# Bias products folded on VectorE, first weights loaded in halves, and three first chunks of cells made among the last features

### Which function is being tuned?

```python
h = relu(layernorm(x))
q, k, v = h @ Wq.T + bq, key @ Wk.T + bk, value @ Wv.T + bv
s = (q @ k.T / 64) * adj                      # 4096 x 4096
s = where(abs(s) < 1e-5, -1e9, s)
x = x + (softmax(s) @ v) @ Wm.T + bm
h = relu(layernorm(x))
for each of 8 heads:                          # W[h]: 512 x 64
    Wh = h @ W[h]
    e = leaky_relu((Wh @ a1[h])[:, None] + (Wh @ a2[h])[None, :], 0.2)
    out[h] = elu(softmax(where(adj > 0, e, -9e15)) @ Wh)
x = x + mlp(concat(out))                      # W1..W4, three relus, biases b1..b4
```

### What was edited?

The key-query weights are loaded in two halves each, and the Wk with Wq products run with the contraction tile outermost, so that the first eight need only the first halves. VectorE multiplies the weight tiles by the bias columns and sums the four tiles (`fold`, 12 operations), between its fourth and its fifth low copy; TensorE then sums over the partitions in ten products with ones: nine of one column, one of 512. One semaphore is merged with another in attention.

At the start of graph attention ScalarE makes the first gates after pairs 23, 25 and 28 (before: 25 and 29), VectorE makes three full first cells after products 27, 28 and 30 (before: the cell of chunk 0 and the lower cell of chunk 1, after 29 and 30), and TensorE's first head waits for 30 of the 32 products, its second head for all.

```diff
@@ weight_products, loads
-            for dst, src in ((wk, d["L0_gnn_Wk"]), (wq, d["L0_gnn_Wq"])):
-                sp.dma_start(dst, src.rearrange("(t p) n -> p t n", p=P)).then_inc(loaded_qk, 16)
+            for i in range(2):
+                for dst, src in ((wk, d["L0_gnn_Wk"]), (wq, d["L0_gnn_Wq"])):
+                    sp.dma_start(dst[:, 2 * i:2 * i + 2], src.rearrange("(t p) n -> p t n", p=P)[:, 2 * i:2 * i + 2]).then_inc(loaded_qk[i], 16)
@@ weight_products, TensorE
-            pe.wait_ge(loaded_qk, 32)
-            for a, b, bank in ((wk, wq, 0), (wv, wm, 4)):
-                if bank:
-                    pe.wait_ge(loaded_vm, 96)
+            for o in range(T):
+                if o % 2 == 0:
+                    pe.wait_ge(loaded_qk[o // 2], 32)
                 for e in range(T):
-                    for o in range(T):
-                        last = nc.tensor.matmul(psum[:, bank + e, :], a[:, o, e * P:(e + 1) * P], b[:, o, :],
-                                                start=(o == 0), stop=(o == T - 1))
-                    last.then_inc(product_done, 1)
+                    last = nc.tensor.matmul(psum[:, e, :], wk[:, o, e * P:(e + 1) * P], wq[:, o, :], start=(o == 0), stop=(o == T - 1))
+                    if o == T - 1:
+                        last.then_inc(product_done, 1)
+            pe.wait_ge(loaded_vm, 96)
+            for e in range(T):
+                for o in range(T):
+                    last = nc.tensor.matmul(psum[:, T + e, :], wv[:, o, e * P:(e + 1) * P], wm[:, o, :],
+                                            start=(o == 0), stop=(o == T - 1))
+                last.then_inc(product_done, 1)
 
             pe.wait_ge(product_copied, 2 * T)
-            for w, bias, col in ((wq, bk, 0), (wk, bq, T)):
+            pe.wait_ge(wa_step, 4 * T + 3 * T + 3)
+            for k in range(2):
                 for e in range(T):
-                    for o in range(T):
-                        last = nc.tensor.matmul(psum[:, 5, col + e:col + e + 1], w[:, o, e * P:(e + 1) * P],
-                                                bias[:, o:o + 1], start=(o == 0), stop=(o == T - 1))
-            for o in range(T):
-                last = nc.tensor.matmul(psum[:, 5, 2 * T:2 * T + 1], bk[:, o:o + 1].broadcast_to([P, P]),
-                                        bq[:, o:o + 1], start=(o == 0), stop=(o == T - 1))
-            last.then_inc(product_done, 1)
-            for o in range(T):
-                last = nc.tensor.matmul(psum[:, 7, :], bv[:, o:o + 1].broadcast_to([P, P]), wm[:, o, :],
-                                        start=(o == 0), stop=(o == T - 1))
-            last.then_inc(product_done, 1)
+                    nc.tensor.matmul(psum[:, 5, k * T + e:k * T + e + 1], folded[:, k, e * P:(e + 1) * P], ones, start=True, stop=True)
+            nc.tensor.matmul(psum[:, 5, 2 * T:2 * T + 1], dot.broadcast_to([P, P]), ones, start=True, stop=True).then_inc(product_done, 1)
+            nc.tensor.matmul(psum[:, 7, :], ones.broadcast_to([P, P]), folded[:, 2], start=True, stop=True).then_inc(product_done, 1)
@@ weight_products, VectorE
-            for n in range(2 * T):
+            def low_product(n):
                 dve.wait_ge(high_done, n + 1)
                 dst = keep["wqk" if n < T else "wvm"]
                 nc.vector.scalar_tensor_tensor(out=dst[:, 1, n % T, :], in0=psum[:, n, :], scalar=UP, in1=dst[:, 0, n % T, :],
                                                op0=ALU.mult, op1=ALU.subtract).then_inc(product_copied, 1)
+
+            def fold(k, w, bias, step):
+                nc.vector.tensor_scalar(folded[:, k], w[:, 0], bias[:, 0:1], None, ALU.mult).then_inc(wa_step, 1)
+                for o in range(1, T):
+                    dve.wait_ge(wa_step, step + o)
+                    nc.vector.scalar_tensor_tensor(out=folded[:, k], in0=w[:, o], scalar=bias[:, o:o + 1], in1=folded[:, k],
+                                                   op0=ALU.mult, op1=ALU.add).then_inc(wa_step, 1)
+
+            for n in range(T):
+                low_product(n)
+            dve.wait_ge(loaded_vm, 96)
+            for i in range(2):
+                dve.wait_ge(loaded_qk[i], 32)
+            step = 4 * T
+            for k, (w, bias) in enumerate(((wq, bk), (wk, bq), (wm, bv))):
+                fold(k, w, bias, step)
+                step += T
+            nc.vector.memset(ones, 1.0).then_inc(wa_step, 1)
+            nc.vector.tensor_tensor(dots, bk, bq, ALU.mult).then_inc(wa_step, 1)
+            dve.wait_ge(wa_step, step + 2)
+            nc.vector.tensor_reduce(dot, dots, AX, ALU.add).then_inc(wa_step, 1)
+            for n in range(T, 2 * T):
+                low_product(n)
@@ head_features, ScalarE
-            split(3, 24)
-            made["last_splits"] = lambda after: split(24, 2 * PAIRS, after)
@@ head_features, VectorE
-            split(4, 28)
-            made["last_products"] = lambda after: split(28, 2 * PAIRS, after)
@@ graph_attention, ScalarE
-            EARLY_GATES = (25, 29)
+            EARLY_GATES = (23, 25, 28)
@@ graph_attention, VectorE, in head()
                     combine_step(2 * (c - FIRST))
-                    if c:
+                    if c > (chunks[0] if chunks else 0):
                         above(n - 1, c - 1)
                     combine_step(2 * (c - FIRST) + 1)
@@ graph_attention, VectorE
             def first_cells(u):
-                c = u - (2 * CHUNKS * 2 - 1 - EARLY_CELLS)
-                if 0 <= c < EARLY_CELLS:
+                if u in CELLS_AFTER:
+                    c = CELLS_AFTER.index(u)
                     dve.wait_ge(made["feature_done"], 28)
-                    head(0, START, 0, None, (c, c + 1))
-
-            FIRST, START, EARLY_CELLS = CHUNKS // 2, 0, 2
+                    wait_alone(dve, s_in[0], 16, sems.dve)
+                    if c in BY_DVE:
+                        compare(0, 0, 0, c)
+                    dve.wait_ge(edges_in[c // PIECE], 16)
+                    below(0, 0, 0, c)
+                    above(c, c)
+
+            FIRST, START, CELLS_AFTER = CHUNKS // 2, 0, (27, 28, 30)
+            EARLY_CELLS = len(CELLS_AFTER)
@@ graph_attention, TensorE
             pe.sem_inc(head_step, 14)
             for done, value in made["products"]:
-                pe.wait_ge(done, value)
+                pe.wait_ge(done, value - 2)
             pe.wait_ge(*made["group_columns"])
...
                         for c in range(CHUNKS):
+                            if (gr, b, h, c) == (0, 0, 1, 0):
+                                for done, value in made["products"]:
+                                    pe.wait_ge(done, value)
                             if (gr, b, h) == (0, 0, 0):
                                 for done, value in made["parts"]:
                                     pe.wait_ge(done, 4 * c + 4)
```

More of the change, by code:

```diff
@@ L72, in sem @@
             return sems.new((name))
-        wk, wq, wv, wm, w_all, a_rows, w_a, bm, bq, bk, bv, w_half = views(
-            room, *[(T, 512)] * 4, (T, WIDE), (2, 512), (1, 512), (1, 512), (1, T), (1, T), (1, T), (T, WIDE))
+        wk, wq, wv, wm, w_all, a_rows, w_a, bm, bq, bk, bv, w_half, folded, small = views(
+            room, *[(T, 512)] * 4, (T, WIDE), (2, 512), (1, 512), (1, 512), (1, T), (1, T), (1, T), (T, WIDE), (3, 512), (1, 8))
+        dots, dot, ones = small[:, 0, 0:T], small[:, 0, T:T + 1], small[:, 0, T + 1:T + 2]
         w_a, bm, bq, bk, bv = (x[:, 0] for x in (w_a, bm, bq, bk, bv))
         w_half = w_half.rearrange("p t n -> p (t n)").bitcast(F16).rearrange("p (a t n) -> p a t n", a=2, t=T)
-        loaded_qk, loaded_vm, loaded_heads = sem("loaded_qk"), sem("loaded_vm"), sem("loaded_heads")
+        loaded_qk = [sem(f"loaded_qk{i}") for i in range(2)]
+        loaded_vm, loaded_heads = sem("loaded_vm"), sem("loaded_heads")
         product_done, product_copied = sem("product_done"), sem("product_copied")
@@ L490, in attention @@
         made["heads_in"], made["slots"] = heads_in, slots
-        res_in, ones_in, stored, narrowed = (sem(n) for n in ("res_in", "ones_in", "stored1", "narrowed"))
+        res_in, stored, narrowed = (sem(n) for n in ("res_in", "stored1", "narrowed"))
         adj_in = [sem(f"adj_in{i}") for i in range(2)]
         scored, score_free = sem("scored"), sem("score_free")
-        abs_done, mark_done, pair_done, least_done, least_clear, bound_in = (sem(n) for n in ("abs_s", "mark_s", "pair_s", "least_s", "least_clear", "bound_in"))
+        abs_done, mark_done, pair_done, least_done, least_clear, constants_in = (sem(n) for n in ("abs_s", "mark_s", "pair_s", "least_s", "least_clear", "constants_in"))
         halves_done, top_row, shifted, high_done, weight_done, low_done = (sem(n) for n in ("halves", "top_row", "shifted", "high1", "weight_s", "low1"))
@@ L618, in _ @@
             other_scores(0, 0)
-            pe.wait_ge(ones_in, 1)
+            pe.wait_ge(constants_in, 2)
             for done, value in made["values"]:
@@ L639, in _ @@
```

(14 more changed lines are left out.)

### What does the profiler show before the change?

The page is one execution under the profiler, slowest core; times in us unless marked ns, Lnnn a source line. Parts: engine busy times, 40 slices in busy tenths (PEclk is TensorE's granted clock), DMA queues, the critical chain, the costliest instruction groups (busy, mean ns, idle before and its releaser), DMA issues. The chain is left out here.

```text
span 3069.4 us, 86594 instructions
## 1 busy us (share of the span) xinstructions
PE 3001.8 (98%) x28894; PEld 2373.0 (77%) x28902; DVE 2463.1 (80%) x4418; ACT 2071.6 (67%) x3270; POOL 265.2 (9%) x328
## 2 busy tenths in 40 slices
PE   8999999999999999999989899999999999999998
PEld 4557666666666666666656899999999999999954
DVE  4666888888888888888888988888888888888875
ACT  2553544444544444544465799999999999999765
POOL 0220000000000000000143420000000000000000
PEclk8999999999999999999999999999999999999999
DMA  5443323333333332223341511111124111111144
GB/s 189 169 163 100 76 76 79 76 78 78 86 89 89 89 89 70 80 75 79 76 130 63 178 46 53 54 50 51 53 85 154 50 53 55 52 57 56 55 158 151
DMA packets 206957, 269.24 MB, mean 88 GB/s; under 512 B 13168, under 2 KB 153968, under 8 KB 204400
## 3 DMA queue, kind: packets, MB, share of 16 engines
q1 hardware_dynamic: 197296, 224.93, 22.5%
q0 software_dynamic: 9408, 40.90, 7.7%
HBM read 270.71 MB, written 62.19 MB: 108 GB/s over the span
## 5 line engine op out<-in xcount | busy, mean ns | idle before, releaser
L1758 PE MATMUL psum<-x_parts,h_room 128*128 128x195 bf16 (+1 forms) x16384 | 1169.6, 235 | 15.8 <-DVE h_room L1638 8.5
L1758 PEld LDWEIGHTS psum<-x_parts,h_room 128*128 128x128 fp8e4 x16384 | 1167.2, 98 | 18.2 <-DVE words L1284 7.6
L1582 ACT ACTIVATE h_room<-s_row,gate_d 128x512 int8<-128x512 f32 x1792 | 1100.1, 708 | 49.0 <-DVE h_room L1632 27.8
L1632 DVE TENSOR_TENSOR h_room<-h_room 128x512 int32<-128x512 int32 x512 | 354.2, 692 | 83.8 <-issue 31.4
L577 PE MATMUL psum<-v,prob 128*128 (+1 forms) x1024 | 389.9, 381 | 13.7 <-DVE prob L712 13.4
L799 ACT ACTIVATE weight<-strip 128x512 f32 x256 | 161.3, 630 | 339.7 <-DVE strip L650 335.4
L579 PE MATMUL psum<-v,prob 128*128 (+1 forms) x1024 | 389.9, 381 | 0.0
L578 PE MATMUL psum<-v,prob 128*128 (+1 forms) x1024 | 389.7, 381 | 0.0
L1638 DVE TENSOR_TENSOR h_room<-h_room 128x512 int32<-128x512 int32 x512 | 351.8, 687 | 5.8 <-issue 4.8
L559 PE MATMUL psum<-h_t,g 128*128 128x256 f16 x3072 | 339.5, 273 | 2.4 <-DVEq L637 2.4
L559 PE MATMUL psum<-h_t_odd,g 128*128 128x256 f16 x3072 | 338.0, 273 | 0.0
(11 more groups left out here) (195 smaller groups left out, 2819.1 us busy)
## 6 DMA issues: line engine op xcount, KB each, us to landing
adj<-adjT SPq DMA_DIRECT2D x256, 256.0 KB, 2.6
h_room<-edge_dram SPq DMA_DIRECT2D x64, 512.0 KB, 4.0
edge_dram<-adjT POOLq DMA_DIRECT2D x32, 512.0 KB, 10.9
s_row<-srow_dram SPq DMA_DIRECT2D x64, 256.0 KB, 3.2
key_t<-keyT SPq DMA_DIRECT2D x8, 1024.0 KB, 6.0
x_tile<-x SPq DMA_DIRECT2D x32, 256.0 KB, 2.8
value_t<-valueT SPq DMA_DIRECT2D x8, 1024.0 KB, 5.7
ht_dram<-h_stage SPq DMA_DIRECT2D x16, 512.0 KB, 2.8
```

Source lines behind the costliest of these rows:

```text
L1582: ins = nc.scalar.activation(gate[:, c % RING, a], s_row[:, h % 2], ACT.Sign, scale=1.0, bias=node["gate_d"][:, t:t + 1, gr * GROUP + h])
L1632: nc.vector.tensor_tensor(words_of(lower[:, slot]), words_of(gate[:, slot]), words_of(edges[:, t:t + CHUNK, :]), ALU.bitwise_and).then_inc ...
L1758: return nc.tensor.matmul(psum[:, h % 2 * SUBS + s, cols], stationary, x[:, h, tile].rearrange("p q c -> p (q c)"), start=start, stop=stop ...
```

### How long did it take before?

| | |
|---|---|
| median of 3 runs | 3068.77 us |
| profiled execution | 3071.05 us, span 3069.4 us |
| busy: TensorE, VectorE, ScalarE, GpSimd | 3001.8, 2463.1, 2071.6, 265.2 us |
| mean granted TensorE clock | 0.988 of full speed |
| granted clock from 40 to 54 us, from 54 to 61 us | 0.57, 0.63 |
| granted clock from 1725 to 1765 us | 0.91 |
| chain that ended last | TensorE 40% of the span, line 1758 alone 36% |

### What happened to the run time?

Change in run time: -0.18%.

The kernel takes 3062.36 us, the median of 20 runs (3060.28 to 3064.98); the kernel before, beside it, 3068.29 us (3065.16 to 3071.00). The ratio is 0.9982, 95% interval 0.9975 to 0.9989: 0.18% faster, 5.5 us by the ratio, 5.9 us by the medians. The forecast was 3061.5 us with a range of 3057 to 3066.5. The loops that the new gates and cells are called from now begin at pair 23 on ScalarE and at pair 27 on VectorE.

What follows compares the result with a forecast made beforehand. VectorE was to bound the start of the key products, with TensorE nearly full from there on. Some 9.5 us sooner, less about 2.5 for the restart, gave 7 us; with 0.3 from the early chunks, 3061.5 us, range 3057 to 3066.5.

Steps and rivals of the forecast that it cites:

- the bias products left TensorE's path: Kernel start: ten products replace TensorE's bias products; key products start some 9.5 us sooner, and the stretch gives 7 us.
- VectorE bounds the new start: First key products wait for VectorE, busy with first keys and values until 50.95 us, plus three tiny operations: about 51.5.
- The folds cost nothing: Twelve folds on VectorE, 7 to 8 us, fit where it waits for ScalarE; copies end near 41.5 to 42.
- The restart at half rate: TensorE comes to the first key products nearly idle and runs at half rate, costing about 2.5 us.
- The early cells: Three chunks beside the last features instead of one; next chunk starts near 1757 against 1758.8 us; 0.3 us gained.

### Why was the prediction right, and where a step was off?

**The main cause: the bias products left TensorE's path.** Before, TensorE spent 41.14 to 60.92 us on bias products in many passes, and no key product could start. With them replaced by ten, the first key products begin at 51.48 us, 9.4 us sooner; 7.6 us are left at the second set of key products, 7.3 at the end of the features, and the kernel is 5.5 us faster (ratio 0.9982, 0.9975 to 0.9989). With this stretch changed alone the ratio was 0.9977 (0.9968 to 0.9986), with the early gates and cells alone 1.0004 (0.9995 to 1.0013): the gain is all from here. How large it is, one pair of traces doesn't tell: in the kernel with the early cells alone, which is the kernel before up to pair 23, the second set of key products began at 64.86 us instead of 67.34 and the features ended at 1736.22 instead of 1740.55. Against that trace only 5.1 and 2.9 us are left at these two places. The times give the size.

**VectorE bounds the new start: held.** I put the start of the key products at 51.5 us, from the end of VectorE's work on the first values and three tiny operations; it was 51.48. The ten products took 5.9 us, not the estimated 5, and ended at 48.18, still off the path.

**The folds cost nothing: right in number, not in full.** I expected the twelve multiply-and-add operations on VectorE (the folds) to take 7 to 8 us, to fit where it would wait for ScalarE anyway, and to let it end its copies near 42 us. They took 8.4 us and the copies ended at 42.2. With whole loads the folds are free: the key products begin at 51.12 us with them, at 51.09 without. But I had not weighed that the loads in halves bring TensorE's first products forward by 3 us (6.03 instead of 9.2 us). Without folds the halves bring the start of the key products 4.0 us forward (51.09 to 47.12); with folds TensorE waits 5.74 us for VectorE, where with whole loads it waits 2.69. With whole loads and all else of the change the ratio was 0.9980 (0.9971 to 0.9989), the same: the loads in halves bring nothing in this kernel because the folds use the time.

**The restart at half rate: mechanism right, 1.8 us instead of 2.5.** I expected TensorE to come to the key products nearly idle and to pay 2.5 us for a start at half rate. It took 7.14 us for the first 24 key products, 5.34 for the next. With two more products, which nothing reads, put ahead of them the first took 5.34 as well. In the other four kernels with the ten products, without idle work, the first 24 took 6.72 to 8.12 us, so the price was 1.4 to 2.8 us from trace to trace. The windows of TensorE after (window, length, busy and count, granted clock, DMA share, GB/s):

```profile
40.00:51.00 11.00, 5.91 (x20) 0.50 0.30 96
51.50:60.00 8.50, 8.50 (x62) 0.74 0.40 125
```

The granted clock was 0.50, the lower of its two levels, 1.2 of 2.4 GHz, while TensorE made its ten products, and 0.74 in the mean where the key products begin. The Trainium skill, TensorE: Matmul & The Clock Gate, section "What's actually happening", says that the clock has only these two levels and rises with sustained work; the 7.14 and 5.34 us agree.

**The early cells: the step that failed.** I expected the three early chunks to gain 0.3 us: ScalarE's gates would begin 1 us later than before, and the fourth chunk, which needs them, would still begin 1.8 us sooner (near 1757 instead of 1758.8 us on the clock of the trace before). Counted from the start of VectorE's product 22 (its multiplication of feature pair 22, ahead of everything changed there), the gates began 4.2 us later (35.6 us, before 31.4) and the fourth chunk 1.5 us later (41.5 us, before an estimated 40.0). From the gates to the fourth chunk it was 5.85 us, as I had worked out (5.8), so the miss is all in when the gates begin. TensorE idled 5.58 us ahead of the fourth chunk, where I had put 8. The thirteenth chunk began after 65.8 us in the whole change, and likewise with the weights loaded whole and in both kernels without the folds; before it was 63.1, and 62.9 without the early cells. So the early cells lose 2.7 to 2.9 us up to there in the traces, where I had counted a gain. Behind the thirteenth chunk the trace of before then took 2.1 us more than that of after, at a granted clock of 0.50 from 1784 to 1786 us where after had 1.00; so what is left of the loss at the end differs from trace to trace. By the times alone the loss is not settled: 0.9977 without the early cells and 0.9982 with them have intervals that overlap.

The reason for the late gates, read from the trace: ScalarE begins its row of gates when it has split the last pair, and VectorE brought it that pair late. VectorE began product 27 0.8 us later (14.2 us after product 22, before 13.4), and between there and the end of product 31 it took 19.1 us (1724.47 to 1743.53) where it took 15.6 before (1732.22 to 1747.81). Three more operations of the cells, one lower and two upper, are 2.1 us at 0.69 us each. Four of the six took 1.40 to 1.61 us, all of them beside GpSimd, which is 3.3 us more than at 0.69; before, one of three did (1.65 us), 1.0 us more. The operations that split the pairs took 0.8 us less than before. The timeline of VectorE and GpSimd after:

```profile
1726.43 1.57 POOL L1093 TENSOR_TENSOR stage<-words,stage 128x512 bf16<-128x512 f32 x1
1726.92 1.61 DVE L1655 TENSOR_TENSOR h_room<-h_room 128x512 int32<-128x512 int32 x1
1727.95 1.58 POOL L1093 TENSOR_TENSOR x_parts<-words,x_parts 128x512 bf16<-128x512 f32 x1
1728.57 1.50 DVE L1661 TENSOR_TENSOR h_room<-h_room 128x512 int32<-128x512 int32 x1
...
1740.12 0.69 DVE L1655 TENSOR_TENSOR h_room<-h_room 128x512 int32<-128x512 int32 x1
1740.34 1.46 POOL L1093 TENSOR_TENSOR stage<-words,stage 128x512 bf16<-128x512 f32 x1 [1.50 <-ACT stage L1227]
1740.84 1.50 DVE L1661 TENSOR_TENSOR h_room<-h_room 128x512 int32<-128x512 int32 x1
```

The cell operation that starts ahead of GpSimd's takes 0.69 us, those that start during one 1.50 to 1.61. The Trainium skill, SBUF — State Buffer, section "Who interferes with whom", says that a VectorE instruction with two inputs in SBUF contends with a GpSimd instruction that reads SBUF; these rows agree. No run took GpSimd's work away there, so its share of the late gates is read, not shown.

**The sum.** I had 7 us from the bias products and 0.3 us from the early cells, which gave 3061.5 us. The traces have 5.1 to 7.6 us less 2.7 to 2.9, and the times 5.5: 3062.36 us, inside the range. The early cells lost instead of gaining, a cheaper restart (1.8 us instead of 2.5) gave a part of it back, and the range of 3057 to 3066.5 us had room for both: it covered the miss by its width. The gain, 0.18%, lay just under the 0.2% to which I gave 0.62.

### What carries over to other kernels?

Ask of any serial prologue which engine has slack and move the many small passes of the full one there; then ask which wait ends next, since that one caps the gain (here VectorE at 51 us, and after it the restart). Two savings that fill the same slack don't add: a transfer made earlier is worth nothing behind an engine that has just been given work. Work pulled ahead of a stage helps only if the piece after it comes no later; three chunks early were paid for with the fourth late. And look at the same stretch in a second trace before a difference of some us is believed: two traces with the same program up to the key products had their second set 2.5 us apart.

### What did the runs show of the hardware?

TensorE took 3.57 us for 16 one-column passes where the granted clock was 0.50 (after a wait of 5.74 us) and 1.95 us where it was 1.00 (with whole loads, after a wait of 2.69 us). The wait alone does not set this price: without folds the wait was 1.41 us with either kind of load, and the 16 passes took 1.95 us with halves and 3.00 with whole loads, where the clock fell from 1.00 to 0.50 while they ran.

The 64 one-column passes of before did not hold the rate. The granted clock was 1.00 from 41 to 42 us, 0.52 from 42 to 44 and 0.50 from 44 to 54, though TensorE was busy all the time from 42 us on. In the kernel with the early cells alone, with the same passes, it was 0.94 from 42 to 44 us and 0.50 from 44 to 50.

VectorE's bitwise operations on 128x512 words took 0.69 us alone and mostly 1.40 to 1.61 beside GpSimd.
